# Low parts of two experts' weighted activations: made by GpSimd in place of VectorE

### What does this kernel compute?

```python
def moe(tokens, router_w, w1, b1, w2, b2):
    logits = tokens @ router_w.T
    probs = softmax(logits)
    rw, re = top_k(probs, 2)
    rw = rw / max(rw.sum(-1, keepdims=True), 1e-12)
    combine = zeros((N, 8)).at[arange(N)[:, None], re].set(rw)
    out = tokens
    for e in range(8):
        h = gelu(tokens @ w1[e] + b1[e], approximate=False)
        out = out + combine[:, e:e + 1] * (h @ w2[e] + b2[e])
    return out

h = layernorm(x)
h = relu(((1 + eps) * h + adj @ h) @ W1 + b1) @ W2 + b2
x = x + h
x = x + moe(layernorm(x), router_w, w1, b1, w2, b2)
```

### Which lines change?

GpSimd gets a function `low`, the same subtraction as VectorE's, with a semaphore of its own (`pool_lo_ready`). It calls it for experts 6 and 7 of a group right behind the deviation of the second layernorm two groups on (`ln2_rstd`), and VectorE's calls for these experts are gone. VectorE's low parts are counted six to a group in place of eight, and the waits of the weighing and of the second matmuls are changed to match. The calls on GpSimd and VectorE of the other stretches (start and drain) are moved in the same way.

```diff
--- before.py
+++ after.py
@@ -56,6 +56,8 @@
     assert D == P and N == NC * P and H == HC * P and GG * NC == T and GROUPS % 2 == 0 and E == 8 and HC == 2
     DEPTH = 4
     PAIR = 2
+    BY_DVE = 6
+    BY_POOL = E - BY_DVE
     PARTS = 4
     AGAIN, HIGH, LOW, WHOLE = range(PARTS)
     PART = E * T
@@ -245,6 +247,7 @@
         gc_ready = sem("gc_ready")
         hi_ready = sem("hi_ready")
         lo_ready = sem("lo_ready")
+        pool_lo_ready = sem("pool_lo_ready")
         down_done = sem("down_done")
         yT_ready = sem("yT_ready")
         o_ps = sem("o_ps")
@@ -513,6 +516,14 @@
                 nc.gpsimd.tensor_tensor(c_parts[:, LOW].rearrange("p e t -> p (e t)"), whole,
                                         c_parts[:, HIGH].rearrange("p e t -> p (e t)"),
                                         ALU.subtract).then_inc(route_step, 1)
+
+            def low(i, e):
+
+                if absent(i):
+                    return
+                pool.wait_ge(hi_ready, i.count(E, e + 1))
+                nc.gpsimd.tensor_tensor(gc_lo[:, e % DEPTH, :], gc[:, e % DEPTH, :], gc_hi[:, e % DEPTH, :].bitcast(F32),
+                                        ALU.subtract).then_inc(pool_lo_ready, 1)
 
             const.n = 0
             const(nc.gpsimd.memset(ident[:], 0.0))
@@ -551,11 +562,13 @@
             combine_weights(group[1])
 
             def iteration(i):
-                b, n, f = i.at(-1), i.at(1), i.at(2)
+                a, b, n, f = i.at(-2), i.at(-1), i.at(1), i.at(2)
                 residual(b)
                 ln1_rstd(n)
                 add_bias(n)
                 ln2_rstd(i)
+                low(a, 6)
+                low(a, 7)
                 gap_first(i)
                 add_self(nc.gpsimd, pool, f)
                 combine_weights(i)
@@ -565,11 +578,17 @@
             ln1_rstd(group[15])
             add_bias(group[15])
             ln2_rstd(group[14])
+            low(group[12], 6)
+            low(group[12], 7)
             gap_first(group[14])
             combine_weights(group[14])
             residual(group[14])
             ln2_rstd(group[15])
+            low(group[13], 6)
+            low(group[13], 7)
             residual(group[15])
+            low(group[14], 6)
+            low(group[14], 7)
 
 
         @block.scalar
@@ -982,8 +1001,12 @@
 
                 if last(i) and e >= DEPTH:
                     dve.wait_ge(down_done, i.count(E, e + 1 - DEPTH))
+                elif e >= DEPTH:
+                    dve.wait_ge(lo_ready, i.count(BY_DVE, e + 1 - DEPTH))
+                elif e + DEPTH < BY_DVE:
+                    after(dve, lo_ready, i.count(BY_DVE, e + 1 + DEPTH - BY_DVE))
                 else:
-                    after(dve, lo_ready, i.count(E, e + 1 - DEPTH))
+                    after(dve, pool_lo_ready, i.count(BY_POOL, e + 1 + DEPTH - E))
                 nc.vector.tensor_tensor(gc[:, e % DEPTH, :], g_sb[:, e, :], c_bc[:, i.parity, e, :],
                                         ALU.mult).then_inc(gc_ready, 1)
 
@@ -1087,8 +1110,6 @@
             z_centre(group[2])
             weigh(group[0], 7)
             z_scale(group[2])
-            low(group[0], 6)
-            low(group[0], 7)
             weigh(group[1], 0)
             z_low(group[2])
             weigh(group[1], 1)
@@ -1116,11 +1137,9 @@
                 weigh(b, 7)
                 z_centre(n)
                 low(b, 5)
-                low(b, 6)
                 z_scale(n)
                 weigh(i, 0)
                 weigh(i, 1)
-                low(b, 7)
                 z_low(n)
                 weigh(i, 2)
                 weigh(i, 3)
@@ -1144,8 +1163,6 @@
             ln2_stat(group[15])
             low(group[13], 5)
             z_centre(group[15])
-            low(group[13], 6)
-            low(group[13], 7)
             z_scale(group[15])
             weigh(group[14], 0)
             weigh(group[14], 1)
@@ -1167,8 +1184,6 @@
             low(group[14], 4)
             weigh(group[14], 7)
             low(group[14], 5)
-            low(group[14], 6)
-            low(group[14], 7)
             weigh(group[15], 0)
             weigh(group[15], 1)
             weigh(group[15], 2)
@@ -1305,7 +1320,10 @@
                     pe.wait_ge(x1_ready, 2)
                     pe.wait_ge(w2_split, 1)
                 with_high(bankY[:], w2_hi[:, e, :], w2_lo[:, e, :], gc_hi[:, e % DEPTH, :], e == 0)
-                pe.wait_ge(lo_ready, i.count(E, e + 1))
+                if e < BY_DVE:
+                    pe.wait_ge(lo_ready, i.count(BY_DVE, e + 1))
+                else:
+                    pe.wait_ge(pool_lo_ready, i.count(BY_POOL, e + 1 - BY_DVE))
                 mm(bankY[:], w2_hi[:, e, :], gc_lo[:, e % DEPTH, :], False, e == E - 1).then_inc(down_done, 1)
 
             def bias(i):
```

### What does the profiler show before the change?

How to read it: one execution, slowest core, us unless ns; L and a number is a source line. 1 busy time by engine, 2 the same in 40 slices (tenths; PEclk the granted TensorE clock), 3 DMA queues, 4 the chain that set the end, 5 groups by cost and what they waited for, 6 DMA issues and landing times. The chain is left out here.

```text
span 330.4 us, 6801 instructions
## 1 busy us (share of the span) xinstructions
PE 320.2 (97%) x1719; PEld 264.5 (80%) x1719; DVE 289.2 (88%) x963; ACT 242.2 (73%) x471; POOL 179.1 (54%) x273
## 2 busy tenths in 40 slices
PE   5999999999999999999999999999999999999995
PEld 2668787888888888888888888888888888878685
DVE  2668889999989999998989999898999989979982
ACT  1465788877787878778786888778688777868640
POOL 4639093755829284573919476392837649062200
PEclk9799999999999999999999999999999999999999
DMA  5921519183463817455371836537191744217092
GB/s 160 283 64 46 240 34 327 56 277 112 157 205 88 290 48 240 147 194 175 124 253 37 282 102 194 195 109 248 52 320 52 249 141 165 94 37 262 6 303 54
DMA packets 39946, 53.04 MB, mean 161 GB/s; under 512 B 2506, under 2 KB 31732, under 8 KB 39924
## 3 DMA queue, kind: packets, MB, share of 16 engines
q1 hardware_dynamic: 39696, 52.77, 49.2%
q10 hardware_dynamic: 228, 0.02, 0.1%
HBM read 47.54 MB, written 4.46 MB: 157 GB/s over the span
## 5 line engine op out<-in xcount | busy, mean ns | idle before, releaser
L653 ACT ACTIVATE g_sb<-bankH,mb1T 128x512 f32<-128x512 f32 x128 | 86.4, 687 | 27.4 <-PE bankH L1187 27.0
L987 DVE TENSOR_TENSOR gc<-g_sb,c_bc 128x512 f32<-128x512 f32 x128 | 86.7, 699 | 2.1 <-issue 1.8
L995 DVE TENSOR_TENSOR gc_lo<-gc,gc_hi 128x512 fp32r<-128x512 f32 x120 | 81.5, 698 | 1.9 <-ACT gc_hi L663 1.9
L663 ACT ACTIVATE gc_hi<-gc 128x512 fp32r<-128x512 f32 x120 | 72.9, 631 | 3.1 <-DVE gc L987 1.6
L1187 PE MATMUL bankH<-zT_hi,w_lo 128*128 128x512 f32 x128 | 54.8, 428 | 0.2
L492 POOL TENSOR_TENSOR gap<-top 128x4 f32<-128x4 f32 x14 | 2.9, 210 | 91.3 <-DVE top L930 91.3
L1187 PE MATMUL bankH<-zT_lo,w_hi 128*128 128x512 f32 x128 | 50.5, 395 | 0.0
L1187 PE MATMUL bankH<-zT_hi,w_hi 128*128 128x512 f32 x128 | 50.5, 394 | 0.0
L1187 PE MATMUL bankY<-gc_hi,w_lo 128*128 128x512 f32 x120 | 49.3, 411 | 0.0
L1187 PE MATMUL bankY<-gc_lo,w_hi 128*128 128x512 f32 x120 | 47.4, 395 | 0.0
L1187 PE MATMUL bankY<-gc_hi,w_hi 128*128 128x512 f32 x120 | 47.2, 393 | 0.0
(11 more groups left out here) (147 smaller groups left out, 643.9 us busy)
## 6 DMA issues: line engine op xcount, KB each, us to landing
c_bc<-c_row SPq DMA_DIRECT2D x64, 512.0 KB, 5.7
adj_sb<-in_adj SPq DMA_DIRECT2D x16, 512.0 KB, 7.6
x_sb<-in_x SPq DMA_DIRECT2D x16, 256.0 KB, 6.6
out<-o_sb SPq DMA_DIRECT2D x16, 256.0 KB, 2.3
w_sb<-in_L_ffn_w SPq DMA_DIRECT2D x2, 512.0 KB, 5.8
c_lines<-cT SPq DMA_DIRECT2D x16, 48.0 KB
W_sb<-in_L_gnn_W SPq DMA_DIRECT2D x2, 128.0 KB, 5.5
c_row<-c_whole SPq DMA_DIRECT2D x16, 16.0 KB, 1.4
```

What stands on the lines that cost most here:

```text
L653: nc.scalar.activation(g_sb[:, e, :], bankH[e % 2][:], ACT.Gelu, bias=mb1T[:, e:e + 1]).then_inc(g_ready, 1)
L663: nc.scalar.activation(gc_hi[:, e % DEPTH, :], gc[:, e % DEPTH, :], ACT.Copy).then_inc(hi_ready, 1)
L987: nc.vector.tensor_tensor(gc[:, e % DEPTH, :], g_sb[:, e, :], c_bc[:, i.parity, e, :], ALU.mult).then_inc(gc_ready, 1)
L995: nc.vector.tensor_tensor(gc_lo[:, e % DEPTH, :], gc[:, e % DEPTH, :], gc_hi[:, e % DEPTH, :].bitcast(F32), ALU.subtract).then_inc(lo_read ...
```

### How fast was the old version?

| | |
|---|---|
| median of 3 runs | 330.93 us (330.49 to 332.93) |
| the profiled execution | 332.29 us, span 330.4 us |
| PE busy | 320.2 us (97%) |
| DVE busy | 289.2 us (88%) |
| ACT busy | 242.2 us (73%) |
| POOL busy | 179.1 us (54%) |
| mean granted clock of TensorE | 0.994 |
| L987 DVE gc, 128x512 | x128, mean 699 ns |
| L995 DVE gc_lo, 128x512 | x120, mean 698 ns |
| L663 ACT gc_hi, 128x512 | x120, mean 631 ns |
| L477 POOL res, 128x512 | x16, mean 1703 ns |

### What happened to the run time?

Slower: a run takes 4.1% more time than it did.

The changed kernel takes 345.44 us (median of 4 runs, 345.34 to 346.36), beside 331.50 us for the kernel before (4 runs, 330.49 to 332.93). The ratio is 1.041, with a 95% interval of 1.037 to 1.045. The spans of the two profiled executions are 344.6 and 330.4 us, at granted clocks of 0.999 and 0.994 of TensorE's full speed, so the clock has no part in it.

A forecast was written before the change was run, and what follows sets the result against it. TensorE was taken to bound the kernel; new waits of 0.4 to 0.8 us, likeliest 0.5, in some 13 groups gave 331 + 6.5 = 337.5 us. The prediction was 337.0 us, between 331.0 and 341.5.

The forecast's parts named there:

- TensorE bounds the kernel, and VectorE's saved work buys nothing.: Whole kernel: TensorE is busy 97% of the span, so VectorE's two saved subtractions of about 0.7 us a group gain nothing.
- VectorE and GpSimd exclude each other on two inputs from SBUF.: Each group: GpSimd's low part of expert 6, about 1.29 us, holds up VectorE's scaling of z.
- the small tilt operation in the drain: Sign of the exclusion: VectorE's tiny tilt operation took 1.33 us beside GpSimd's sum from 308.50 to 310.25 us.
- TensorE's transposes of z get a new wait of about 0.4 us.: Each group: scaling ends near 168.25 us, while the transposes had started at 168.14, so TensorE newly waits about 0.4 us.
- the 1.05 forecast: Delay of VectorE's scaling of z in the group shown: its end moves from near 167.2 to near 168.25 us.
- the earlier weight load: TensorE takes the weights for its transposes of z 0.2 us before they start; used in forecasting their wait.
- The router waits some 0.7 us in all if GpSimd gets in twice.: If expert 7 also precedes the weighing, VectorE's low part of zT ends near 171.4 us; the router had started at 170.66.
- The start and the drain change little: Start and drain: little change, since the subtractions there have TensorE work beside them.

### Why the direction was right and the size was not

A group below is one step of the pipeline, 512 tokens. There are sixteen; the eleven steady ones in the middle took 19.06 us each before the change. The forecast was right that GpSimd and VectorE would get in each other's way. It failed in two steps: it expected TensorE's transposes of z to wait about 0.4 us in every group, and they lost 0.06 us; and its sum had nothing for the start and the drain, nor for GpSimd's small steps on the routing weights, which together cost 7.9 us.

- **The main cause.** GpSimd's two added subtractions read SBUF at the moment when VectorE wants to run operations with two inputs in SBUF, and the two engines exclude each other for whole instructions. The scaling of z took 1.79 us in place of 0.68 and the two weighings behind it 2.37 in place of 1.28. With the two subtractions left out the kernel took 331.8 us (the kernel before took 332.5 beside it) and 19.06 us in a group. With two memsets of the same length in their place, which only write SBUF, the steady groups also took 19.06 us, and the scaling 0.69. With the subtractions there it was 19.55 us in eight groups, about 20.95 in three, and 345.4 us in all.
- **"TensorE bounds the kernel, and VectorE's saved work buys nothing."** Right. With the two subtractions made by neither engine the ratio to the kernel before was 0.998 (0.995 to 1.000).
- **"VectorE and GpSimd exclude each other on two inputs from SBUF."** Right, and by the mechanism forecast from the small tilt operation in the drain. The Trainium skill says so too (SBUF — State Buffer, section Who interferes with whom): a VectorE instruction with two SBUF inputs contends with a GpSimd instruction that reads SBUF, not with one that only writes it. By that rule the memsets should cost the scaling nothing, and the trace agrees: 0.69 us beside 2.55 us of memsets.
- **"TensorE's transposes of z get a new wait of about 0.4 us."** Wrong in the steady groups. The scaling did end about 0.9 us later, near the 1.05 forecast, but the transposes began right behind it, at 174.15 after 174.09, and TensorE lost 0.06 us. It had been 0.94 us from the scaling's end to the transposes, and nearly all of that was free. By the forecast's own times the wait comes to 0.1 us, or 0.3 with the earlier weight load counted on top, not 0.4. With expert 6 alone on GpSimd the scaling took 1.78 us, and the undisturbed groups 19.12 us, 0.06 more than before.
- **"The router waits some 0.7 us in all if GpSimd gets in twice."** Right as a mechanism, and it is the term that carries the steady groups, at 0.5 us in place of 0.7. The low part of zT stands in VectorE's order behind both held-up places and came 0.8 us later, not 1.3. So the router came 2.94 us behind the transposes in place of 2.52. With the 0.06 us above that makes the measured 0.49 us in a group. That the forecast's likeliest value was 0.5 us is luck in part: the transposes gave less than was forecast and the stretch from them to the router more.
- **What the sum left out: held-up routing steps.** Three groups lost 1.4 us more each, 4.2 us in all. In the undisturbed groups VectorE began its top two of the logits 2.07 us behind the router, 1.61 before the change. The kernel's loop runs four times, two groups each time, and in the three groups that follow a return to its top it was another 0.3 us. GpSimd's multiplication on the way to the routing weights, 32 elements, then began 0.01 to 0.02 us behind VectorE's choice of experts and ended only when VectorE had run five operations with two SBUF inputs in a row: 2.67 us in place of 0.24, and TensorE waited 1.2 us for the routing weights. With the loop written out, which takes the return away and changes no operation, the kernel took 341.0 us, 4.4 us less, and all groups 19.55 us. The signs were in the trace before: in the drain two of GpSimd's routing steps had taken 1.53 and 2.04 us beside VectorE.
- **"The start and the drain change little."** Wrong by 3.7 us. Up to the transposes of the fourth group it took 1.28 us more. In the third group the transposes came 0.06 us behind the scaling before the change already, so nothing there was free: the scaling took 1.77 us and TensorE waited 1.14 us for it, the very wait that had been forecast for the steady groups. The drain, from the transposes of group 14 to the end, took 50.3 us in place of 47.9. With the two subtractions left out it took 47.8, with expert 7's alone on GpSimd 48.1 and with expert 6's alone 49.0, so GpSimd's subtractions cost it too. In the changed kernel TensorE was idle 0.79 us ahead of the last group's router and waited 0.36 us for a low part of VectorE's, which it had not done before; how the rest divides is not shown.
- **The sum.** Forecast were 331 + 13 x 0.5 = 337.5 us. In the profiled executions 8 x 0.49 + 3 x 1.89 = 9.6 us came in the eleven steady groups, 3.7 us in start and drain, and 0.84 us ahead of anything that the change touches, for which no cause was found.
- **The two moves don't add up.** Expert 7 alone on GpSimd gave 332.9 us (ratio 1.003): its subtraction fell into a wait of VectorE. Expert 6 alone gave 340.3 us (1.022). Together they gave 345.4, since expert 6 made VectorE so late that expert 7 fell on the weighings. With both started only after the scaling of z it was 338.6 us (1.017).

What stays open is how the next turn is given. In the undisturbed groups GpSimd is let in between two of VectorE's operations, and in the three others it isn't. Each time that the multiplication took 2.67 us VectorE's choice had begun 0.01 to 0.03 us ahead of it, and where in a steady group the multiplication began 0.04 us or more ahead it took about 0.24. But a lead alone does not explain it: in the drain of the kernel before GpSimd's next step began 0.05 us ahead of VectorE's choice and took 1.53 us all the same. GpSimd's and VectorE's timelines there:

```profile
289.51 1.53 POOL L503 TENSOR_TENSOR tilt<-tilt,plus 128x32 f32<-128x32 f32 x1
```

```profile
289.56 0.18 DVE L950 TENSOR_TENSOR chosen<-lg,rest 128x32 f32<-128x32 f32 x1
```

### What carries over to other kernels?

Before work is moved from VectorE to GpSimd, lay GpSimd's new operation over VectorE's timeline. Where VectorE runs operations with two inputs in SBUF, one of GpSimd's subtractions of 1.29 us held VectorE up for 1.1 us, more than the 0.6 us that VectorE gave up. Where VectorE waits for another engine it cost nothing, as expert 7 alone showed. Nor did it where one of VectorE's inputs lies in PSUM: in the kernel before, the output sum and the low part that follows it took their own 0.69 and 0.68 us beside GpSimd's two sums on the adjacency. GpSimd's and VectorE's timelines there:

```profile
173.74 1.44 POOL L296 TENSOR_TENSOR adj_sb<-adj_sb,diag 128x256 f32<-128x256 f32 x2 [0.17 <-POOL tilt L494]
```

```profile
174.01 0.69 DVE L1004 TENSOR_TENSOR o_sb<-bankO,res 128x512 f32<-128x512 f32 x1
174.62 0.68 DVE L852 TENSOR_TENSOR aT_lo<-bankA,aT_hi 128x512 fp32r<-128x512 f32 x1
```

Then look at GpSimd's small steps on a chain that TensorE waits for: a row of VectorE's two-input operations can stretch a 0.24 us step to 2.67 us, and whether it does hung on hundredths of a microsecond here.

### What did the runs show of the hardware that was not expected?

- A GpSimd step of 32 elements was held up for five of VectorE's instructions in a row, 2.67 us in place of 0.24. The forecast had reckoned only with VectorE being held up, by one GpSimd operation at a time.
- Two memsets of GpSimd, harmless to operations with two SBUF inputs, held up a cast of VectorE from fp32 to fp32r with one SBUF input: 2.19 us for 64 elements, against 0.20. The Trainium skill (SBUF — State Buffer, section Who interferes with whom) names casts among the operations that can, when their operands allow it, enter a mode with both port pairs, and such an operation and one of GpSimd exclude each other. The trace agrees, though no run shows which mode the cast was in.
- A return to the top of the loop showed as 0.35 us of idle time of VectorE ahead of its top two. In the kernel before it cost no group anything, and without it the changed kernel took 4.4 us less.
